# DLRM tower on one core: low columns by three DMAs, and another order for chunk 2's layers

### What does this kernel compute?

```python
e = jnp.stack([tbl_0[ids[:, 0]], ..., tbl_26[ids[:, 26]]], axis=1)      # (512, 27, 128)
interactions = jnp.einsum('bnd,bmd->bnm', e, e)
i, j = jnp.triu_indices(27, k=1)
z = interactions[:, i, j]                                              # (512, 351)
h = jnp.concatenate([z, dense_ctx], axis=1)                            # (512, 367)
h = jnp.maximum(h @ W_top1 + b_top1, 0.0)                              # 512 wide
h = jnp.maximum(h @ W_top2 + b_top2, 0.0)                              # 256 wide
y = h @ W_top3                                                         # (512, 1)
```

### What does the change do?

The low columns now go in three sets of columns (1 to 4, 5 to 7, 8 to 10) to three quadrants, so that `move` issues three DMAs for each chunk instead of four. The first set starts at another row; the fourth quadrant is free of moved rows, and the dense features sit there, one group of four for each tile. For chunk 2 the second half's low columns are staged first (`staged`), the moving DMAs wait for that, and the other columns follow in copies parted by quadrant (`parted`), which write no rows where the DMAs write. The last chunk's `late_out` is parted likewise. TensorE's order changes: chunk 1's layers stand a little earlier, chunk 2's layer 1 goes between the quarters of the last chunk's products, its layer 2 to both sides of the last transposes, and its layer 3 to the end; `keep_busy` has 4 multiplications instead of 8.

```diff
+MOVED_SETS = ((1, 4), (5, 7), (8, 10))
...
-    return (upper - 1) // (TILES - 1), moved_row(features) + lower, (upper - 1) % (TILES - 1)
+    j = [first <= upper <= last for first, last in MOVED_SETS].index(True)
+    return j, moved_row(j, features) + lower, upper - MOVED_SETS[j][0]
+def moved_row(j, features):
+    return features - 1 if j == 0 else features - 1 - QUADS
...
-        def columns_out(copy, c, h, s, rows_of, tiles):
+        def columns_out(copy, c, h, s, rows_of, tiles, quadrants=range(QUADS)):
             b0 = s * BLOCKS + h * REGION
-            for j in range(QUADS):
+            for j in quadrants:
...
+        def parted_out(copy, c, h, strips):
+            for s in strips:
+                found = products(h, F - 1)[QUAD * s:QUAD * s + F - 1]
+                columns_out(copy, c, h, s, found[:, :, LOW:F - 1], slice(0, TILES), (0, QUADS - 1))
+                columns_out(copy, c, h, s, found[0:MOVED, :, LOW:F - 1], slice(0, TILES - 1), range(1, QUADS - 1))
+                last = columns_out(copy, c, h, s, found[:, :, LOW + QUADS * (TILES - 1):F - 1],
+                                   slice(TILES - 1, TILES), range(1, QUADS - 1))
+            return last
...
-        def late_out(copy, r, strips):
+        def late_out(copy, tiles, quadrants, strips):
+            r0, r1 = tiles
+            count = F - 1 if r1 == TILES else MOVED
...
-                for j in range(QUADS):
-                    last = copy(pairs[QUAD * j:QUAD * j + count, LASTC, r, b0:b0 + 2 * BLOCKS - 1:2],
-                                found[QUAD * s:QUAD * s + count, :, s % 2, QUADS * (r - TILES + LATE_TILES) + j])
+                for j in quadrants:
+                    n = QUADS * (r0 - TILES + LATE_TILES) + j
+                    last = copy(pairs[QUAD * j:QUAD * j + count, LASTC, r0:r1, b0:b0 + 2 * BLOCKS - 1:2],
+                                found[QUAD * s:QUAD * s + count, :, s % 2, n:n + QUADS * (r1 - r0 - 1) + 1:QUADS]
+                                .rearrange("p g r -> p r g"))
...
@@ block.sync
+                for j, (first, last) in enumerate(MOVED_SETS):
+                    at = QUAD * j + moved_row(j, F)
+                    sp.dma_start(pairs[at:at + last, c, 0:last - first + 1, :],
+                                 stage[0:last, c % 2, first - 1:last, :]).then_inc(s_moved[c % 2], 16)
...
-                    if c < LASTC:
+                    if c < STAGED:
                         sp.wait_ge(s_pairs[e], REGIONS * (c + 1))
                     else:
-                        sp.wait_ge(s_stage[e], 1)
+                        sp.wait_ge(s_stage[e], c - STAGED + 1)
+                        if c < LASTC:
+                            sp.wait_ge(s_pairs[e], REGIONS * c + 1)
...
@@ block.tensor
             def layer1(c, blocks):
                 pe.wait_ge(s_moved[c % 2], moved_count(c))
+                if c == STAGED:
+                    for e in range(2):
+                        pe.wait_ge(s_pairs[e], REGIONS * (c + 1))
...
-            layer1(1, h1_order(1)[0:2])
+            layer1(1, h1_order(1))
             transposes(14)
-            layer1(1, h1_order(1)[2:4])
+            layer2(1, (0, 1))
             gram(2, 0, 0)
-            layer2(1, (0, 1))
+            layer2(1, (2, 3))
             gram(2, 0, 1)
-            layer2(1, (2, 3))
+            transposes(15)
             gram(2, 1, 0)
-            transposes(15)
+            layer3(1)
             gram(2, 1, 1)
-            layer3(1)
             transposes(16)
-            keep_busy(2, 8)
+            keep_busy(2, 4)
             transposes(17)
             gram(3, 0, 0)
             gram(3, 0, 1)
+            layer1(2, h1_order(2)[0:2])
             gram(3, 1, 0)
+            layer1(2, h1_order(2)[2:4])
+            transposes(18)
             gram(3, 1, 1)
-            layer1(2, h1_order(2)[0:2])
-            transposes(18)
-            layer1(2, h1_order(2)[2:4])
-            layer2(2)
+            layer2(2, (0, 1))
             last_transposes()
-            layer3(2)
+            layer2(2, (2, 3))
             late_gram(0)
             late_gram(1)
...
             layer2(LASTC)
+            layer3(2)
             layer3(LASTC)
...
@@ block.vector
+            def staged(c, h):
+                dve.wait_ge(s_gram, c * REGIONS + h + 1)
+                for s in (0, 1):
+                    last = stage_out(nc.vector.tensor_copy, c, h, s, F - 1)
+                last.then_inc(s_stage[0], 1)
+            def parted(c, h):
+                parted_out(nc.vector.tensor_copy, c, h, (0, 1)).then_inc(s_pairs[0], 1)
...
+                late_out(nc.vector.tensor_copy, (TILES - LATE_TILES, TILES), (0, QUADS - 1), (0, 1))
                 for r in range(TILES - LATE_TILES, TILES):
-                    late_out(nc.vector.tensor_copy, r, (0, 1)).then_inc(s_late[0], 1)
+                    late_out(nc.vector.tensor_copy, (r, r + 1), range(1, QUADS - 1), (0, 1)).then_inc(s_late[0], 1)
...
             gram_out(2, 0)
-            h2_block(1)
-            gram_out(2, 1)
+            staged(2, 1)
+            y_row(1)
             transposed(16)
-            y_row(1)
+            parted(2, 1)
             early_stage(0)
             early_columns(0)
+            h1_blocks(2, h1_order(2))
+            transposed(18)
             early_stage(1)
-            early_columns(1)
-            h1_blocks(2, h1_order(2)[0:2])
-            transposed(18)
-            h1_blocks(2, h1_order(2)[2:4])
             dve.wait_ge(s_tp, END + 1)
             end_out(nc.vector.tensor_copy, 0).then_inc(s_embend[0], 1)
+            early_columns(1)
             h2_block(2)
-            y_row(2)
             late_part()
             h1_blocks(LASTC, h1_order(LASTC))
             h2_block(LASTC)
+            y_row(2)
             y_row(LASTC)
```

More of the change, by code:

```diff
@@ L47, in pair_place @@
         return (upper - low - 1) % QUADS, lower, (upper - low - 1) // QUADS
-    return (upper - 1) // (TILES - 1), moved_row(features) + lower, (upper - 1) % (TILES - 1)
-def moved_row(features):
-    return features - 1 - QUADS
+    j = [first <= upper <= last for first, last in MOVED_SETS].index(True)
+    return j, moved_row(j, features) + lower, upper - MOVED_SETS[j][0]
+def moved_row(j, features):
+    return features - 1 if j == 0 else features - 1 - QUADS
 def slot_order(features):
@@ L94, in dlrm_tower @@
     LOW = low_columns(F)
[L95 to L98, removed]
+    MOVED = moved_row(1, F)
+    MOVES = len(MOVED_SETS)
+    assert LOW == MOVED_SETS[-1][1] and CHUNKS == 4
+    assert all(moved_row(j, F) + last <= QUAD for j, (first, last) in enumerate(MOVED_SETS))
+    assert all(last - first + 1 <= (TILES if j == 0 else TILES - 1) for j, (first, last) in enumerate(MOVED_SETS))
     assert w1.shape[1] == TILES
@@ L107, in dlrm_tower @@
     LASTC = CHUNKS - 1
+    STAGED = LASTC - 1
     EARLY_GROUPS = LASTC * NG + sum(b <= LATE for a, b in GROUPS)
@@ L302, in two_samples @@
             return embT[:, b0:b0 + 2, a:b]
-        def late_out(copy, r, strips):
-            count = F - 1 if r == TILES - 1 else MOVED
+        def late_out(copy, tiles, quadrants, strips):
+            r0, r1 = tiles
+            count = F - 1 if r1 == TILES else MOVED
             found = wide[:, 0, 0:BLOCKS * 2 * LATE_COLUMNS].rearrange("p (g u n) -> p g u n", u=2, n=LATE_COLUMNS)
@@ L335, in _ @@
             sp.wait_ge(s_cleared, 1)
[L336 to L339, removed]
+            for r in range(TILES):
+                sp.dma_start(pairs[P - DROWS:P, :, r, :],
+                             dense[r].rearrange("d (c b) -> d c b", c=CHUNKS)).then_inc(s_dense, 16)
             sp.wait_ge(s_low, K)
@@ L613, in _ @@
             pe.wait_ge(s_small, 48)
-            pe.wait_ge(s_dense, 16 * QUADS)
+            pe.wait_ge(s_dense, 16 * TILES)
             layer1(0, h1_order(0))
@@ L755, in _ @@
             y_row(0)
-            h1_blocks(1, h1_order(1)[0:2])
+            h1_blocks(1, h1_order(1))
             transposed(14)
-            h1_blocks(1, h1_order(1)[2:4])
+            h2_block(1)
             gram_out(2, 0)
-            h2_block(1)
-            gram_out(2, 1)
+            staged(2, 1)
+            y_row(1)
             transposed(16)
-            y_row(1)
+            parted(2, 1)
             early_stage(0)
             early_columns(0)
+            h1_blocks(2, h1_order(2))
+            transposed(18)
             early_stage(1)
-            early_columns(1)
-            h1_blocks(2, h1_order(2)[0:2])
-            transposed(18)
-            h1_blocks(2, h1_order(2)[2:4])
             dve.wait_ge(s_tp, END + 1)
             end_out(nc.vector.tensor_copy, 0).then_inc(s_embend[0], 1)
+            early_columns(1)
             h2_block(2)
-            y_row(2)
             late_part()
@@ L819, in gram_out, with staged, parted @@
                 pairs_out(nc.scalar.copy, c, h, (2, 3)).then_inc(s_pairs[1], 1)
+            def staged(c, h):
+                act.wait_ge(s_gram, c * REGIONS + h + 1)
```

(18 more changed lines are left out.)

### Where does the old version spend its time?

The page is one execution under the profiler, slowest core; times in us unless marked ns, Lnnn a source line. Parts: engine busy times, 40 slices in busy tenths (PEclk is TensorE's granted clock), DMA queues, the critical chain, the costliest instruction groups (busy, mean ns, idle before and its releaser), DMA issues.

```text
span 114.9 us, 3948 instructions
## 1 busy us (share of the span) xinstructions
PE 105.1 (92%) x1696; PEld 90.0 (78%) x1696; DVE 72.9 (63%) x175; ACT 52.3 (46%) x143; POOL 71.1 (62%) x75
## 2 busy tenths in 40 slices
PE   4999999999999979999997999799896599979892
PEld 4666786887887968999886997699686499959890
DVE  0889999999998898307647664131980665130922
ACT  4180636717806950206937572311971652120921
POOL 2777778787787777777767777777776750000000
PEclk9999999999999999999999999999999557999999
DMA  2994987739654239712222212211222130000000
GB/s 32 284 268 99 238 208 234 201 70 285 144 170 104 56 56 379 258 47 60 69 51 58 74 47 56 74 46 51 63 57 60 49 73 19 0 0 6 0 0 3
DMA packets 4929, 11.63 MB, mean 101 GB/s; under 512 B 2128, under 2 KB 2308, under 8 KB 4784
## 3 DMA queue, kind: packets, MB, share of 16 engines
q1 hardware_dynamic: 2736, 6.92, 20.7%
q0 software_dynamic: 2176, 4.46, 15.5%
HBM read 11.24 MB, written 0.00 MB: 98 GB/s over the span
## 4 chain that ended last, share of the span: by engine, by line
PE 76%; DVE 6%; issue 6%; POOL 5%; DMA 3%; ACT 1%; POOLq 0%; DVEq 0%
PE acc L403 22%; PE acc L446 12%; PE wide L488 11%; PE acc L514 7%; PE tp L459 5%; POOL rows L383 5%; PE acc L556 5%; PE wide L504 3%; PE wide L395 3%; DMA rows<-in_tbl_dram,idx 3%; DVE pairs L311 3%; PE acc L571 2%; DVE low L679 2%; PE acc L576 2%; PE acc L564 2%
## 5 line engine op out<-in xcount | busy, mean ns | idle before, releaser
L383 POOL DMA_INDIRECT rows<-in_tbl_dram,idx x68 | 70.3, 1035 | 21.8 <-issue 19.5
L669 DVE TENSOR_SCALAR onehot<-wanted,rownum 125x1024 fp32r<-125x1024 f32 x40 | 27.4, 749 | 1.1 <-ACT wanted L794 1.1
L403 PE MATMUL acc<-onehot,high 125*128 125x512 f32 x48 | 19.6, 440 | 0.1
L273 DVE COPY pairs<-wide 26x64 f32<-26x64 f32 (+1 forms) x64 | 13.3, 208 | 9.9 <-PE wide L488 9.1
L446 PE MATMUL acc<-onehot,high 125*128 125x256 f32 x64 | 17.1, 302 | 0.7 <-DVE low L679 0.7
L488 PE MATMUL wide<-embT 128*26 128x26 f32 (+1 forms) x1024 | 14.7, 191 | 3.1 <-issue 2.4
L403 PE MATMUL acc<-onehot,low 125*128 125x512 f32 x48 | 17.4, 393 | 0.0
L488 PEld LDWEIGHTS wide<-embT 128*26 128x26 f32 (+1 forms) x1024 | 12.1, 103 | 6.2 <-issue 4.7
L514 PE MATMUL acc<-pairs,w_sb 128*128 128x128 f32 x112 | 16.0, 301 | 0.4 <-DVE pairs L311 0.4
L446 PE MATMUL acc<-onehot,low 125*128 125x256 f32 x64 | 15.8, 282 | 0.0
L273 ACT COPY pairs<-wide 26x64 f32<-26x64 f32 (+1 forms) x64 | 12.7, 198 | 6.6 <-PE wide L488 5.7
(11 more groups left out here) (46 smaller groups left out, 93.9 us busy)
## 6 DMA issues: line engine op xcount, KB each, us to landing
table<-in_tbl_dram SPq DMA_DIRECT2D x10, 448.0 KB
rows<-in_tbl_dram,idx POOLq DMA_INDIRECT x68, 3.1
w_sb<-in_w_dram SPq DMA_DIRECT2D x1, 1024.0 KB, 4.9
table<-in_tbl_dram SPq DMA_DIRECT2D x10, 52.0 KB
w_sb<-in_w_dram SPq DMA_DIRECT2D x1, 512.0 KB, 6.4
pairs<-in_dense_dram SPq DMA_DIRECT2D x4, 8.0 KB
pairs<-stage SPq DMA_DIRECT2D x4, 4.5 KB
pairs<-stage SPq DMA_DIRECT2D x4, 9.0 KB
```

What stands on the lines that cost most here:

```text
L273: last = copy(pairs[QUAD * j:QUAD * j + rows_of.shape[0], c, tiles, b0:b0 + REGION], rows_of[:, :, j:j + QUADS * (tiles.stop - tiles.start ...
L383: pool.indirect_dma_start(row(c, t), None, gathered[t - K], bass.IndirectOffsetOnAxis(ap=idx[:, c, t - K:t - K + 1].bitcast(U32), axis=0), ...
L403: return nc.tensor.matmul(acc[:, pick_bank(p, t), :], part[:, p % 2, t, k, :], onehot[:, (HOT[p] + k) % HOTBUFS, t, :], start=start, stop= ...
L669: nc.vector.tensor_scalar(onehot[:, n % HOTBUFS, 0:WIDTH[p], :], wanted[:, p % 2, 0:WIDTH[p], :], rownum[:, k:k + 1], None, ALU.is_equal). ...
```

### How fast was the old version?

| | |
|---|---|
| three runs | 118.11 us (116.85 to 119.1) |
| the profiled execution | 116.68 us, span 114.9 us |
| mean granted TensorE clock | 0.97 |
| TensorE matmul busy | 105.1 us, 92% |
| VectorE busy | 72.9 us, 63% |
| ScalarE busy | 52.3 us, 46% |
| GpSimd busy | 71.1 us, 62% |
| last indirect gather issued | 92.73 us |

### What happened to the run time?

The edit saved 4.5% of the run time.

The changed kernel takes 112.82 us (median of four runs, 111.78 to 114.53) against 118.19 us (four runs, 116.85 to 119.1): ratio 0.955, 95% interval 0.941 to 0.969. It is faster by 5.4 us, about twice what was forecast, and lies 0.8 us under the forecast range.

The account below looks back on a forecast made before the run. TensorE and its clock were taken to set the pace. Savings of 1.2 us (1.0 + 0.4 - 0.2) if the clock falls, 3.5 us if it holds, weighted 2.8 us, took 118.11 to 115.3 us, range 113.6 to 117.9.

Parts of the forecast that it names:

- first term: Chunk 2's layer 1 between the last chunk's quarters: if the clock holds, 1.8 us plus perhaps 0.5 of 1.1 us idleness saved.
- The sum for a held clock: Whole kernel: 3.5 us saved if the denser mix keeps the clock up, given a little better than even odds.
- The weighting: Whole kernel: savings with the clock falling and holding, weighted to 2.8 us "with some of both".
- falls as before: Case that the granted clock still drops around chunk 2's layer 1: 1.2 us saved in all.
- holds: Case that the denser mix keeps TensorE's clock up: 3.5 us saved, a little better than even odds.
- second term: Between last transposes and late products: half of layer 2 fills 1.17 us of copies and layer 3, saving 1.0 us.
- third term: VectorE's late copies fall from 16 to 12, so the last layer 1 tile's 0.39 us wait goes: 0.4 us saved.
- The 0.2 us that layer 3 was to cost at the end: Chunk 2's layer 3, moved to the end, can give back some 0.2 us of the saving.
- The parted copies were called hidden: Chunk 2's divided copies, about 0.4 us more per engine, lie off the path, covered by the products before the layers.
- The strongest case to the other side: Less filler, earlier gather waits: clock falls sooner, layer 1 loses another 1.8 us, copies delay products 0.5 us: 119.2 us; no separate chance.

### Why was the prediction wrong: right places, its first term far too small?

**The main cause.** Chunk 2's layer 1 now stands between the quarters of the last chunk's products. With this one placement undone, the changed kernel took 114.87 us and not 112.82 (ratios to the kernel before of 0.980 and 0.955, each on its own chip), so it carries over half of the gain. In the profiled executions some 2 us of that are the quarters, which stand apart without holes, and the rest is the clock, which fell once layer 1 was behind them and slowed the last layer 1 by 1.5 us. It works only if chunk 2's low columns are moved early: with the new order and the old copies and DMAs the kernel took 117.94 us beside 117.33 us before, since layer 1 then waited 2.19 us for those columns and the clock was low.

**Where the 5.4 us are.** From the start of the last chunk's products to the end the profiled executions took 28.10 and 23.18 us. Quarters and layer 1 give 3.89 of these 4.92 us, the divided layer 2 gives 1.14, the last layer 1 gives 0.57, and the late products take 0.62 back. The medians differ by 0.5 us more than that. Part of this can be chance: TensorE reaches its full speed about 6 us later in some executions (a late start, against a quick one). Chunk 0's layer 1 then stood 1.6 to 2.9 us later than in the kernel before's profiled execution, and the record doesn't tell which of the unprofiled executions began so.

**The first term, the clock and the idleness, was the step that failed.** The forecast was that, if the clock held, layer 1 would give back 1.8 us, and that 0.5 us of a 1.1 us hole between the quarters would go: 2.3 us in all, at a little over even odds. In the execution in which the clock held, layer 1 gave 1.52 us. The quarters gave 2.37 us, and the forecast had 0.5 for them: it had priced a part of one hole, and not that four quarters in a row took 5.78 us where they take 3.41 us apart. That this is not mainly the clock is shown by the changed kernel with layer 1 behind the quarters: at the full clock they took 5.36 us, 1.95 us more. The sum for a held clock, 3.5 us, should have been about 5. The weighting was off too: 3.5 and 1.2 us at a little over even odds make about 2.5 us, and not the 2.8 us that were used.

**The hole between the quarters isn't the clock's.** The kernel before has 1.12 us of idle TensorE between the quarters, at the low clock. With layer 1 put back behind the quarters, the changed kernel had a hole of 1.89 us there, at a granted clock of 1.00. Both are put down to "issue", which means that the profile shows nothing that TensorE waited for. The trace's instruction queue begins a transfer at 88.8 us in the kernel before, ahead of the hole that ends at 91.1 us, and at 88.5 us in the other, ahead of the hole that ends at 90.8 us. With fillers between the quarters of the kernel before, a hole of 1.26 us still came, behind the fourth quarter, 2.7 us after such a transfer began; and the hole of 0.39 us in the changed kernel's late products ends 2.3 us after one. In all four kernels with layer 1 between the quarters and the early moving, no "issue" hole over 0.2 us stood between the quarters. This fits quarters whose 64 products and 64 weight loads (0.7 to 0.9 us) outrun the loading of code, and half of layer 1, with 16 of each in 2 us, giving it time. But no run changed the loading by itself, and three fillers of 1.1 us each did not remove the hole, so this stays an inference. The Trainium skill, "Runtime: NRT & Kernel Launch", section "Instruction fetch mechanics", says that instructions are fetched in blocks of 16 KiB over a DMA queue of their own, and that the cost of crossing into the next is mostly hidden. The trace has 13 transfers of that queue with 0.21 MB, which agrees on the size; the holes of 1.12 and 1.89 us would be places where it isn't hidden.

**The clock did its part, but not as an on-off case.** The forecast weighed "falls as before" against "holds". The changed kernel's three other executions have a mean clock of 0.984 or 0.985 against 0.97 in the profiled execution before: about 3.4 us at the low level instead of 6.9 (twice 0.0155 of 110.7 us, twice 0.03 of 115 us), worth up to 1.7 us, a third of the gain. It isn't more: four executions of the kernel before that also had 0.985 took 116.95 to 117.03 us, and the changed kernel's three at that clock took 111.78 to 113.2 us. One execution of the kernel before, at a mean clock of 1.00, took 114.30 us.

**The second term, half of layer 2 over the copies, was right.** Forecast was 1.0 us, and by the two profiles it is 1.14. With layers 2 and 3 of chunk 2 put back, and the copies of layer 2's result where they were, the stretch from layer 2 to the late products took 3.64 us and not 2.42 us, so 1.2 us; that kernel took 115.02 us.

**The third term, fewer late copies, was right.** Forecast was 0.4 us. Twelve copies took 2.50 us where sixteen took 3.17, the wait of 0.39 us was gone, and the last layer 1 took 3.76 us and not 4.33. With the new order and the old late copies it took 4.33 us again, with a wait of 0.41 us. The 0.2 us that layer 3 was to cost at the end came to 0.04 us.

**The parted copies were called hidden, and that holds in only one kind of execution.** Their extra cost was set at 0.4 us for each of the two engines; each had four more copies and 0.6 us more of them. More important, ScalarE copies the last early transposes behind them, and the last chunk's products wait for that copy. In the three profiled executions with a late start and the changed kernel's order on ScalarE, TensorE idled 2.30, 1.68 and 2.50 us for it. An estimate from the quick executions, where 0.7 us pass between transposes and products anyway, leaves some 1.5 us of the 2.30 on the path. In the one with a quick start the products began at 86.65 us, set by the gathered rows, and nothing waited for ScalarE. Exchanging the two steps on ScalarE gave 113.91 us, no gain, but its profiled execution had a quick start as well, so what the copies cost in a late one stays open.

**The strongest case to the other side**, the clock falling sooner over layer 1, happened in one profile: with ScalarE's steps exchanged it fell at 86.7 us, and the first half of layer 1 took 3.75 us. That kernel still took only 113.91 us beside 117.5 us before.

### What carries over to other kernels?

Two neighbouring stretches of one engine, one of many short instructions and one of few long ones, can be worth interleaving even where no data wait is seen: price the whole stretch from start to start, with its "issue" holes, and not only the slow instruction in it. A new order needs its inputs at their new times: look at what each moved step waits for (here DMAs issued at 88.5 us for a step wanted at 91 us), or the order alone gives nothing. When the profiled execution isn't near the median, compare from a step that both traces have, and say what each waited for before it.

### What did the hardware show that was not expected?

- The time at which TensorE reaches its speed differed by 6 us between executions with the same code: the eight products at 12 us took 2.11 us in one and 3.78 us in the other, and chunk 0's layer 1 stood 2.7 us later, while the profile's clock row reads 1.00 in both. Of the eight profiled executions three were quick and five slow in these products. The Trainium skill, "TensorE: Matmul & The Clock Gate", section "What's actually happening", says that the monitor's window runs freely and that the slow beginning varies from run to run; the two traces agree, but the page calls the cost under 1% of a typical span, and here the difference between two beginnings alone was 2.4% (2.7 of 112.7 us).
- An idle stretch alone doesn't foretell a fall. The changed kernel kept 1.00 through 2.30 us of idleness at 87 to 89.5 us; a 2.25 us wait ahead of the late products was followed by a fall within 1 us. With layer 1 put back behind the quarters, the clock fell at about 103 us in a stretch in which TensorE was recorded as busy all the time, in late products of 16 columns each:

```profile
102.00:104.00 2.00, 2.00 (x34) 1.97 (x33) 1.06 (x6) 1.07 (x6) 0.00 (x0) 0.81 0.00 0
```

- One wait of 2.25 us on the path cost far more than itself. With layers 2 and 3 put back and layer 3 waiting behind other copies, the late products behind the wait took 6.77 us instead of 3.91, and the kernel 120.49 us instead of the 115.02 us with the wait at 0.63 us.
